# Four small bias vectors of a four-block image network computed in one batch of column-tiled products

### Which function is being tuned?

```python
h = group_norm(x, gn_w, gn_b)
q = conv1x1(h, wq, bq)
k = conv1x1(h, wk, bk)
v = conv1x1(h, wv, bv)
sim = jnp.einsum('bic,bcj->bij', q2, k2) * scale
attn = jax.nn.softmax(sim, axis=2)
out = jnp.einsum('bcj,bij->bci', v2, attn).reshape(B, C, H, W)
out = conv1x1(out, wp, bp)
return x + out
```

### Which lines change?

The two products of wp with bv, that of wk with bq for layer 1, and that of out_w with the value bias are no longer made in their layers. All four are made in layer 0, at the place where layer 0 made its own `o_b`. The bias column, copied into 32 equal columns by GpSimd, is the stationary operand (128 x 32), the weight is the moving one, 64 columns at a time, and each of the four column tiles of the array (32 columns each) takes a quarter of the output channels. The 256 columns of PSUM are turned in blocks of 32 x 32 by one VectorE transpose, and four small VectorE instructions take `u_b`, both `o_b` and `out_b` out of it. `t_b` now comes of one product of a block of ones (the filler) with four columns of bq times bk, and a reduction on VectorE in place of a copy.

```diff
             def make_t_biases():
-                pe.wait_ge(bq_wide_set, 2)
+                pe.wait_ge(bq_bk_set, 1)
                 pe.wait_ge(u_bias_done[0], 1)
-                for l in range(2):
+                mm(banks[:, BIAS_BANK, T_BIAS:T_BIAS + 2 * CT], filler[:, 0:P].bitcast(F32), bq_bk[:, :, :].rearrange("p l m -> p (l m)"),
+                   start=True, stop=True).then_inc(t_bias_made, 1)
+
+            def make_vectors():
+                pe.wait_ge(v_lo_done[0], 4)
+                pe.wait_ge(vec_wide_set, len(VECTORS))
+                pe.wait_ge(wqk_loaded[1], 2 * DMA)
+                pe.wait_ge(wvp_loaded[1], DMA)
+                pe.wait_ge(out_w_loaded, DMA)
+                for v, w in enumerate((wk[1], wp[0], wp[1], out_w)):
                     for m in range(CT):
-                        ins = mm(banks[:, BIAS_BANK, T_BIAS + l:T_BIAS + l + 1], bq_wide[:, l, m, :], col(l, "bk")[:, m:m + 1], start=m == 0, stop=m == CT - 1)
-                ins.then_inc(t_bias_made, 1)
-
-            def make_o_bias(l):
-                pe.wait_ge(v_lo_done[l], 4)
-                for t in range(CT):
-                    for m in range(CT):
-                        ins = mm(banks[:, O_BIAS_BANK, t:t + 1], wp[l][:, m, tile(t)], col(l, "bv")[:, m:m + 1], start=m == 0, stop=m == CT - 1)
-                ins.then_inc(o_bias_made[l], 1)
-
-            def make_out_bias():
-                pe.wait_ge(out_w_loaded, DMA)
-                pe.wait_ge(v_lo_done[2], 1)
-                for t in range(CT):
-                    for g in range(NG):
-                        ins = mm(banks[:, VW_BANK, t:t + 1], out_w[:, g, tile(t)], col(3, "b")[:, 2 * NG + g:2 * NG + g + 1], start=g == 0, stop=g == NG - 1)
-                ins.then_inc(out_b_made, 1)
+                        columns = w[:, m, 0:C].rearrange("p (t q d) -> p t q d", t=CT, d=D)
+                        for q in range(P // D):
+                            ins = mm(banks[D * q:D * (q + 1), VEC_BANK, v * CT * D:(v + 1) * CT * D], vec_wide[:, v, m, :], columns[:, :, q, :],
+                                     start=m == 0, stop=m == CT - 1)
+                ins.then_inc(vec_made, 1)
...
                 for it in range(2, NT):
                     scores(l, it)
-                    if l < 2 and it == 2:
-                        make_o_bias(l)
+                    if l == 0 and it == 2:
+                        make_vectors()
...
             for t in range(CT):
                 make_v_weights(1, t)
-            make_u_bias(1)
             attend(1)
...
+            def keep_vectors():
+                dve.wait_ge(vec_made, 1)
+                nc.vector.transpose(vec_turned[:, :, :, :].rearrange("p v t d -> p (v t d)"), banks[:, VEC_BANK, 0:len(VECTORS) * CT * D]).then_inc(vec_turned_set, 1)
+                dve.wait_ge(vec_turned_set, 1)
+                nc.vector.tensor_copy(u_b[:, 1, :], vec_turned[:, VECTORS.index("u1"), :, 0]).then_inc(u_bias_done[1], 1)
+                for l in range(2):
+                    tt(o_b[:, l, :], vec_turned[:, VECTORS.index(f"o{l}"), :, 0], col(l, "bp"), ALU.add).then_inc(o_bias_done[l], 1)
+                tt(out_b[:, :], vec_turned[:, VECTORS.index("out"), :, 0], col(3, "b_out"), ALU.add).then_inc(out_b_done, 1)
```

More of the change, by code:

```diff
@@ L140, in build @@
         ones = sb("ones", [P, D])
-        bq_wide = sb("bq_wide", [P, 2, CT, P])
+        vec_wide = sb("vec_wide", [P, 4, CT, D])
+        bq_bk = sb("bq_bk", [P, 2, CT])
+        vec_turned = sb("vec_turned", [P, 4, CT, D])
         u_b = sb("u_b", [P, 2, CT])
@@ L184, in build @@
         wqk_loaded, wvp_loaded, w2_loaded, w3_loaded, out_w_loaded = sems("wqk_loaded", 2), sems("wvp_loaded", 2), sem("w2_loaded"), sem("w3_loaded"), sem("out_w_loaded")
-        ones_set, set_for_pool, bq_wide_set = sem("ones_set"), sem("set_for_pool"), sem("bq_wide_set")
+        set_for_pool, bq_bk_set, vec_wide_set, vec_made, vec_turned_set = (sem(n) for n in ("set_for_pool", "bq_bk_set", "vec_wide_set", "vec_made", "vec_turned_set"))
         uw_made, vw_made, u_bias_made = (sems(n, 2) for n in ("uw_made", "vw_made", "u_bias_made"))
         uw_hi_done, uw_lo_done, vw_hi_done, vw_lo_done = (sems(n, 2) for n in ("uw_hi_done", "uw_lo_done", "vw_hi_done", "vw_lo_done"))
-        u_bias_done, o_bias_made, o_bias_done = (sems(n, 2) for n in ("u_bias_done", "o_bias_made", "o_bias_done"))
-        out_b_made, out_b_done = sem("out_b_made"), sem("out_b_done")
+        u_bias_done, o_bias_done = (sems(n, 2) for n in ("u_bias_done", "o_bias_done"))
+        out_b_done = sem("out_b_done")
         gamma_done, ob2_done = sem("gamma_done"), sem("ob2_done")
@@ L246, in build @@
         FILLER_BANK, FILLERS = 3, (35, 3)
-        O_BIAS_BANK = 7
+        VEC_BANK = 7
+        VECTORS = ("u1", "o0", "o1", "out")
         LAST_BANK = 4
@@ L551, in convolve_values @@
                     pe.wait_ge(x_new[l - 1], CT * NCH)
-                if j2 == 1 and l < 2:
+                if j2 == 1 and l == 0:
                     pe.wait_ge(u_bias_done[l], 1)
@@ L555, in convolve_values @@
                     pe.wait_ge(v_lo_done[l], j2 - 1)
-                if j2 == 2 and l == 2:
-                    pe.wait_ge(out_b_done, 1)
                 w, width = (v_w, VW) if l < 2 else (v_w2, C)
@@ L594, in weigh @@
                 if keys[0] == 0:
-                    if ch == 0 and mt == 1 and l < 2:
-                        pe.wait_ge(o_bias_done[l], 1)
+                    if ch == 0 and mt == 1 and l == 0:
+                        pe.wait_ge(vec_turned_set, 1)
                     if mt == 0:
@@ L628, in attend @@
                     convolve_values(l, 1)
-                    make_out_bias()
                 convolve_values(l, 2)
@@ L1087, in _ @@
             tt(dev_mean[:, :], ident, gmean, ALU.subtract).then_inc(dev_mean_set, 1)
-            for l in range(2):
-                tt(bq_wide[:, l, :, :], ones[:, 0:1].unsqueeze(2).to_broadcast([P, CT, P]), col(l, "bq").unsqueeze(2).to_broadcast([P, CT, P]),
-                   ALU.mult).then_inc(bq_wide_set, 1)
+            at_bq, step = SMALL[0, "bq"][0], SMALL[1, "bq"][0] - SMALL[0, "bq"][0]
+            at_bk = SMALL[0, "bk"][0]
+            tt(bq_bk[:, :, :], *(small[:, at:at + 2 * step].rearrange("p (l s) -> p l s", l=2)[:, :, 0:CT] for at in (at_bq, at_bk)), ALU.mult).then_inc(bq_bk_set, 1)
+            for v, of in enumerate((col(1, "bq"), col(0, "bv"), col(1, "bv"), col(3, "b")[:, 2 * NG:3 * NG])):
+                tt(vec_wide[:, v, :, :], ones[:, :].unsqueeze(1).to_broadcast([P, CT, D]), of.unsqueeze(2).to_broadcast([P, CT, D]),
+                   ALU.mult).then_inc(vec_wide_set, 1)
             def attend(l):
@@ L1231, in split_v_weights @@
                     dve.wait_ge(t_bias_made, 1)
-                    nc.vector.tensor_copy(t_b[:, :], banks[:, BIAS_BANK, T_BIAS:T_BIAS + 2])
+                    nc.vector.tensor_reduce(t_b[:, :], banks[:, BIAS_BANK, T_BIAS:T_BIAS + 2 * CT].rearrange("p (l m) -> p l m", l=2), AX_X, ALU.add)
                 dve.wait_ge(vw_hi_done[l], 1)
@@ L1236, in split_v_weights, with keep_u_bias @@
                 tt(v_w[1][:, :, 0:C], banks[:, VW_BANK, :].rearrange("p (t c) -> p t c", t=CT), v_w[0][:, :, 0:C].bitcast(F32), ALU.subtract).then_inc(vw_lo_done[l], 1)
[L1238 to L1248, removed]
+            def keep_u_bias():
+                dve.wait_ge(u_bias_made[0], 1)
+                nc.vector.tensor_copy(u_b[:, 0, :], banks[:, BIAS_BANK, BIAS:BIAS + CT]).then_inc(u_bias_done[0], 1)
+            def keep_vectors():
[6 more added lines that the diff above has]
+                tt(out_b[:, :], vec_turned[:, VECTORS.index("out"), :, 0], col(3, "b_out"), ALU.add).then_inc(out_b_done, 1)
             def split_u(l, k):
@@ L1286, in finish @@
             def finish(l, ch, mt):
+                if l < 2 and ch == 0 and mt == 0:
+                    dve.wait_ge(o_bias_done[l], 1)
                 for part, (bank, tiles) in enumerate(last_parts(l, ch, mt)):
@@ L1313, in attend @@
                 if l == 2:
-                    keep_out_bias()
                     split_values(l, 1)
@@ L1321, in attend @@
                     row_maximum(l, it)
-                    if l < 2 and it == 2:
-                        keep_o_bias(l)
+                    if l == 0 and it == 2:
+                        keep_vectors()
                     if l == 2 and it == 2:
@@ L1344, in _ @@
             split_normalised(0, 0)
-            keep_u_bias(0)
+            keep_u_bias()
             split_normalised(0, 1)
@@ L1361, in _ @@
             split_normalised(1, 0)
-            keep_u_bias(1)
             split_normalised(1, 1)
```

### What did one profiled run look like?

The page is one execution under the profiler, slowest core; times in us unless marked ns, Lnnn a source line. Parts: engine busy times, 40 slices in busy tenths (PEclk is TensorE's granted clock), DMA queues, the critical chain, the costliest instruction groups (busy, mean ns, idle before and its releaser), DMA issues.

```text
span 348.5 us, 4810 instructions; the slowest of 8 cores (346.3 to 348.5 us)
## 1 busy us (share of the span) xinstructions
PE 336.7 (97%) x1860; PEld 237.6 (68%) x1860; DVE 237.5 (68%) x363; ACT 169.8 (49%) x313; POOL 140.8 (40%) x94
## 2 busy tenths in 40 slices
PE   8899999999999999999799999999999999999995
PEld 6688888889888888887689866754455445434332
DVE  2475769753867697526794387768777876746974
ACT  1052465420624654404794324385456566679840
POOL 0210555500005555000795442485556778561130
PEclk9899999999999999999999999999999999999999
DMA  6680000000000000000000024658300000000002
GB/s 135 174 244 0 1 2 0 3 0 0 2 0 2 0 1 3 0 0 2 0 2 0 3 65 107 144 126 207 79 1 0 2 1 2 0 2 2 0 32 91
DMA packets 7239, 12.49 MB, mean 36 GB/s; under 512 B 1616, under 2 KB 2832, under 8 KB 7216
## 3 DMA queue, kind: packets, MB, share of 16 engines
q1 hardware_dynamic: 6736, 11.64, 13.0%
q0 software_dynamic: 192, 0.39, 0.5%
q10 hardware_dynamic: 288, 0.15, 0.2%
HBM read 4.80 MB, written 1.05 MB: 17 GB/s over the span
## 4 chain that ended last, share of the span: by engine, by line
PE 81%; DVE 12%; DMA 3%; ACT 2%; issue 1%; SPq 0%; DVEq 0%; ACTq 0%
PE banks L435 34%; PE banks L776 10%; PE banks L787 9%; PE banks L749 6%; PE banks L588 5%; PE banks L794 4%; DMA xa<-in_x 3%; DVE full_max L1278 2%; DVE row_max L1276 2%; DVE half_max L1380 2%; PE banks L710 2%; DVE turned L1284 2%; PE banks L452 1%; PE banks L519 1%; PE banks L460 1%; PE banks L712 1%
## 5 line engine op out<-in xcount | busy, mean ns | idle before, releaser
L1380 DVE TENSOR_REDUCE half_max<-banks 128x1 f32<-128x512 f32 x96 | 59.4, 680 | 20.0 <-PE banks L749 20.0
L435 PE MATMUL banks<-turned,v_hi 128*128 128x512 f32 (+1 forms) x240 | 63.3, 353 | 0.0
L776 PE MATMUL banks<-turned 97*128 97x512 f32 x128 | 49.0, 424 | 0.3 <-ACT h L1040 0.3
L1097 POOL TENSOR_TENSOR probs<-probs,rden 128x1024 f32<-128x1024 f32 x24 | 45.4, 1894 | 1.9
L1095 POOL TENSOR_TENSOR rden<-den,neg_one 128x1 f32<-128x1 f32 x24 | 13.0, 540 | 81.9 <-ACT probs L935 81.8
L435 PEld LDWEIGHTS banks<-turned,v_hi 128*128 128x128 f32 x240 | 41.2, 189 | 5.9 <-issue 0.7
L776 PEld LDWEIGHTS banks<-turned 97*128 97x128 f32 x128 | 23.2, 188 | 28.6 <-issue 13.0
L435 PE MATMUL banks<-turned,v_lo 128*128 128x512 f32 (+1 forms) x120 | 41.7, 348 | 0.0
L935 ACT ACTIVATE probs<-banks,bias 128x1024 f32<-128x1024 f32 x24 | 26.8, 1118 | 27.9 <-DVE bias L1279 25.1
L749 PE MATMUL banks<-turned 96*128 96x512 f32 x96 | 39.7, 419 | 0.5 <-DVE half_max L1380 0.3
L1284 DVE TENSOR_TENSOR turned<-banks,turned 128x512 fp32r<-128x512 f32 x48 | 30.8, 683 | 13.2 <-ACT turned L941 13.2
(11 more groups left out here) (196 smaller groups left out, 646.0 us busy)
## 6 DMA issues: line engine op xcount, KB each, us to landing
turned<-u_lo SPq DMA_DIRECT2D x24, 64.0 KB, 2.0
turned<-v_lo SPq DMA_DIRECT2D x12, 128.0 KB, 2.3
turned<-v_hi SPq DMA_DIRECT2D x12, 128.0 KB, 2.3
turned<-u_hi SPq DMA_DIRECT2D x18, 64.0 KB, 2.0
xa<-in_x SPq DMA_DIRECT2D x2, 512.0 KB, 7.8
raw<-in_w SPq DMA_DIRECT2D x4, 256.0 KB, 7.6
raw<-in_w SPq DMA_DIRECT2D x2, 512.0 KB, 9.4
out<-xa SPq DMA_DIRECT2D x4, 256.0 KB, 2.6
```

Source lines behind the costliest of these rows:

```text
L435: ins = mm(dst, lhs[i], rhs[j], start=first and n == 0, stop=last and n == 2)
L776: mm(dst, stacks[g][1][0:ST + 1, jt // TCH, hd, tile(jt % TCH)], stacks[g][0][0:ST + 1, ch, hd, :], start=True, stop=True).then_inc(ring3_ ...
L1097: tt(probs[:, it % PB, :], probs[:, it % PB, :], rden[:, it:it + 1].to_broadcast([P, N]), ALU.mult).then_inc(p_done[l], 1)
L1380: nc.vector.tensor_reduce(half_max[:, n % 2, m // NCH, m % NCH:m % NCH + 1], max_bank(c), AX_X, ALU.max).then_inc(max3_done, 1)
```

### What were the times without the change?

| what | value |
|---|---|
| device time, median of 3 runs | 349.62 us (348.53 to 351.17) |
| span of the profiled execution, slowest core | 348.5 us (cores 346.3 to 348.5) |
| PE busy | 336.7 us, 97% |
| DVE busy | 237.5 us, 68% |
| ACT busy | 169.8 us, 49% |
| POOL busy | 140.8 us, 40% |
| granted TensorE clock, mean of each die | 0.998 and 1.000 |
| share of PE in the chain that ended last | 81% |
| share of DVE in the chain that ended last | 12% |

### What was expected?

TensorE, busy for 97% of the span, was taken to bound the kernel where the change acts. Removed work of 3.3 us less 2.3 us of new records gave 1.0 us less, 348.6 us, range 346.6 to 350.4 us.

### Faster or slower?

New time over old: 0.9967, so close to no change.

| | before | after |
|---|---|---|
| device time, median of 21 runs each | 349.62 us | 348.51 us |
| ratio, with its 95% interval | 1 | 0.9967 (0.9951 to 0.9983) |
| span of the profiled execution | 348.5 us | 346.9 us |
| PE busy | 336.7 us | 332.9 us |
| DVE busy | 237.5 us | 237.7 us |

The median fell by 1.11 us.

The account below looks back on a forecast made before the run.

Parts of the forecast that it names:

- layer 0's own bias: Layer 0's output bias products, removed from their place: gives back 1.0 us.
- the batch: 64 new small column-tiled records, estimated at 0.03 to 0.04 us each: costs 2.3 us in all.
- query-key product: Takes 0.79 us of the chain, shrinks from eight records to two: gives back 0.6 us.
- layer 2's bias: Output-projection bias, 0.80 us plus a VectorE wait; VectorE, ScalarE and GpSimd pace that loop, so only 0.3 us counted.
- layer 1's output bias: Products of 1.05 us go, with the wait for the last v_lo ahead of them: 1.3 us together.
- Layer 1's u bias: Products of 0.79 us go, but the next product needs ScalarE's h_hi tiles: 0.15 us counted.
- VectorE's added work: About 1 us more work on VectorE beside the batch, fitting in its slack, as it is 68% busy.
- The strongest way to the slow side: 64 small products cost a fixed 0.11 us each, 7.0 us, VectorE waits: 353.3 us; slower by over 1% chance 0.05.

### Why was the prediction right, and where its steps were not?

The forecast was 348.6 us and 348.51 us came, so the time was right. The sum behind it was 1.0 us of fixed gain, and 0.74 us is what the stretches of the two traces show. That the two are close is luck: apart from layer 0's own bias, the sum had 2.35 us of gains where 0.86 us were measured, and 1.3 us of net cost for the batch where 0.12 us was measured. The two errors, 1.49 and 1.18 us, nearly cancel. The rest of the 1.11 us is nothing that the sum named.

**The main cause of the outcome.** Every product that left TensorE met a wait of another engine and gave back only the time up to it: 0.35 us from the shorter query-key product, 0.29 us from layer 2's bias and 0.22 us from layer 1's output bias, less 0.12 us for the batch in place of layer 0's own bias; 0.74 us in all. The cores that kept their clock fit this: with a mean granted clock of 0.998 or more they ended at 346.3 us in the median before and at 345.6 us after. On top of that the device time is that of the slowest of eight cores, and after the change fewer cores lose clock: 5 of 128 core executions had a mean granted clock under 0.997, against 60 of 168 before. In the kernel before, such a core ended at 347.45 us in the median. The mean clock is a rough measure, as it also counts what is lost at the start and behind TensorE's last record; in the profiles, the clock fell in layer 2 on 5 of 32 cores with these products and on none of 32 without. Taking layer 2's eight products out of the kernel before lowered the share to 6 of 72, from 44 of 144 run beside it; putting them back into the kernel after raised it to 23 of 80. How much of the last 0.4 us of the median this makes is not settled: the interval of the ratio, 0.9951 to 0.9983, holds 0.74 us alone as well, and the device time of the kernel before without these products was 0.9989 of its own (0.9959 to 1.0019), which neither shows nor excludes a gain beyond their fixed 0.29 us. The kernel after with these products and layer 1's output bias both put back was at 0.9970, where 0.22 us of its gain are fixed.

**The query-key product: 0.6 us forecast, 0.35 us measured.** It was to shrink from eight records to two. With this part of the change alone, the stretch from layer 0's first tile of normalised input to its first row maximum fell from 15.29 to 14.94 us, exactly as in the full change. In the kernel after, TensorE then waits until 23.88 us for the low part of the value weights, which VectorE ends at 23.82. The step that failed was to take the chain's 0.79 us as free to shrink without asking which wait stands next.

**Layer 1's output bias: 1.3 us forecast, 0.22 us measured.** This was the largest miss, and the same fault. TensorE's 97% busy was taken to mean that it bounds the loop. The 1.3 us had a second fault: its two rows, 1.05 us of products and a 0.53 us wait, add up to 1.58, and nothing says why less was counted. With the bias put back into the kernel after, layer 1's loop took 28.30 us in place of 28.07; made three times over it took 30.06 to 30.09 us on cores at full clock, so that only the work beyond the slack counted. In the kernel after, the second transpose waits 0.68 us for turned data, which ScalarE held back behind the third exponential. With that order turned round in the kernel after, the loop took 27.53 us.

**Layer 1's u bias: 0.15 us forecast, 0.00 measured** (12.68 us from the first tile of normalised input to the first row maximum in both kernels). The mechanism was right: the next products wait for ScalarE's second tile. It left nothing at all, because the second pair of them starts 1.67 us after ScalarE's first tile does, in both kernels.

**Layer 2's bias: 0.3 us forecast, 0.29 us measured.** Here the forecast did ask what paces the loop, and was right: the 0.80 us of products and the wait behind them became a 0.82 us wait for the low part of the values. The figure of 0.3 was worked out from no row, so that it came so close is luck.

**The batch against layer 0's own bias: 1.3 us of cost forecast (2.3 less 1.0), 0.12 us measured.** The mechanism was right and the size was off by a factor of two: 64 records took 1.10 us, 17 ns each, and a second batch behind the first 0.90 us, 14 ns each, where 0.03 to 0.04 us had been forecast. The forecast took an eighth of the 0.13 us of a record of 512 columns, and a quarter of a weight load on top. The eighth alone is 16 ns, which points at the term for the load: the loads last 110 ns each, but overlap, 48 of them within 0.72 us. The Trainium skill's page "TensorE: Matmul & The Clock Gate", section "Part 3: Packing small matmuls — row/col tiling", puts the cost of one more product at another tile position at about 4 ns. The 28 to 34 ns a product seen here (two records each), with a load for every record, are above that. The first transpose behind the batch also took 1.02 us of the chain in place of 0.93.

**VectorE's added work was to fit into its slack, and did.** Its five instructions for the vectors ran from 41.13 to 41.98 us, and the next one began at 42.98 us, when ScalarE had delivered its data.

**The strongest way to the slow side** was that each record of a small product costs 0.11 us whatever its shape, which would have made 353.3 us. At 17 ns a record it is out.

### What carries over to other kernels?

A product that stands in the chain of waits is worth only the distance to the next wait, so before summing, ask of each term which instruction TensorE would wait for if the product were gone; 97% busy does not say that TensorE paces a loop. Narrow vectors are cheap as stationary operands in four column tiles: 64 records for the price of eight one-column ones. And when the metric is the slowest of eight cores, look at the granted clock of every core in several runs, not at one profile: eight one-column records in one loop raised the share of core executions with a mean clock under 0.997 from about 5% to between 21 and 36%. How much device time that cost, these runs do not settle.

### What did the hardware show?

**A VectorE instruction of one element per partition lasted 1.48 us.** In the kernel after, in layer 1's loop:

```profile
117.59 1.89 POOL L1095 TENSOR_TENSOR probs<-probs,rden 128x1024 f32<-128x1024 f32 x1
...
118.84 0.66 DVE L1278 TENSOR_TENSOR full_max<-row_max,t_row 128x1 f32<-128x1 f32 x1
...
125.79 1.89 POOL L1095 TENSOR_TENSOR probs<-probs,rden 128x1024 f32<-128x1024 f32 x1
...
126.22 1.48 DVE L1278 TENSOR_TENSOR full_max<-row_max,t_row 128x1 f32<-128x1 f32 x1
```

The same instruction takes 0.16 us when GpSimd is idle. Here it ends as GpSimd's division does, at 119.50 against 119.48 us and at 127.70 against 127.68 us. Its length is a wait. The Trainium skill's page "SBUF — State Buffer", section "Who interferes with whom", says that a VectorE instruction with two SBUF inputs contends with a GpSimd instruction that reads SBUF, and calls the port pair that the two share an exclusive lock; the trace agrees. The wait closes a round: full_max, bias, exponential, division, next full_max. The biases of steps 4 to 7 start at 115.43, 119.53, 123.63 and 127.73 us, 4.10 us apart, while TensorE's own work of a step is 0.87 + 2.77 = 3.64 us (a transpose and a score in the chain of waits). Counted from the third bias, the same round forecast the 27.53 us of the kernel in which ScalarE splits the first turned tile before the third exponential; its biases too are 4.10 us apart. No run took the contention away by itself, so that it sets the pace is argued from these rows and that forecast.

**The clock fell behind sparse use of TensorE, on some cores and not on others.** In the profile before, core 1 shows it; busy us of PE, PEld, DVE, ACT and POOL, then the granted clock:

```profile
168.00:170.00 2.00, 2.00 (x14) 1.54 (x14) 1.41 (x2) 1.14 (x3) 1.19 (x2) 1.00 0.00 0
170.00:172.00 2.00, 0.94 (x5) 0.37 (x3) 1.97 (x4) 1.88 (x4) 1.78 (x2) 1.00 0.00 0
172.00:174.00 2.00, 1.43 (x10) 1.23 (x9) 2.00 (x3) 1.98 (x4) 1.98 (x2) 0.79 0.00 0
174.00:176.00 2.00, 2.00 (x9) 1.43 (x8) 1.89 (x4) 1.66 (x3) 1.92 (x2) 0.50 0.00 0
176.00:178.00 2.00, 2.00 (x16) 1.96 (x15) 1.97 (x3) 1.78 (x4) 1.92 (x3) 0.86 0.00 0
```

TensorE was busy for 0.94 us of the stretch ahead of the fall; then it ran at 0.50 of 2.4 GHz, which is the lower of its two levels, 1.2 GHz. The loop of layer 2 took 18.20 us on this core and 17.50 on the median one, with the same instructions. Core 0 of the same run has the same gap and stays at 1.00, so the gap alone does not decide. In the kernel with 24 one-column records in a row, the clock fell on five of eight cores, at 113.1 to 113.5 us, right at their end, although PE had been busy for 3.90 of the 4.00 us from 108 to 112 us on core 7. In the kernel before, with eight such records in the same place, it fell there on none of the eight cores. What exactly about layer 2's eight one-column records raises the share, their own low load or the stall around them, was not tried.
